# Four picks of the next step between the two tiles' products, features in three places, products in one buffer

### What is the reference?

```python
e = jnp.stack([tbl_0[ids[:, 0]], ..., tbl_26[ids[:, 26]]], axis=1)   # (2048, 27, 128); tables of 1000 to 125000 rows
interactions = jnp.einsum('bfd,bgd->bfg', e, e).reshape(B, 27 * 27)
z = jnp.concatenate([bottom_mlp_out, interactions[:, TRIL_IDX]], axis=1)   # the 351 pairs i > j
h = jnp.concatenate([z, bottom_mlp_out], axis=1)                           # (2048, 607)
h = jnp.maximum(h @ W_top1 + b_top1, 0.0)   # 512
h = jnp.maximum(h @ W_top2 + b_top2, 0.0)   # 256
y = h @ W_top3
```

### What was edited?

In the order, the first four picks of step s + 1 stand in step s, between the turns of its second tile and mixed with layer 1 of the unit before. Layer 2 and the output of a unit come one step later than they did. So that those picks can be written while the second tile's features are still to be read, `features` has three places: the first tile uses place 0, the second tile places 1 and 2 in turn by step. The products have one buffer instead of two, and three of the six staging places for tables move to the third place of `features`. In step 1 the feature that was gathered is picked instead, so two gathers go and one pick comes. VectorE makes its one-hots in the new order.

```diff
--- before.py
+++ after.py
@@ -40,7 +40,7 @@
 PARTS = [(0, 112), (112, PICK_PART)]
 PICKED = [f for f in range(FEATURES) if ROWS[f] == PICK_ROWS][:NP]
 
-GATHERED_TOO = range(1, 6)
+GATHERED_TOO = range(2, 6)
 GATHERED = [f for f in range(FEATURES) if f not in PICKED] + PICKED[:1]
 SLOTS = GATHERED + PICKED[1:]
 NG = len(GATHERED)
@@ -52,6 +52,17 @@
 
 def picks_of(s):
     return range(1 if s in GATHERED_TOO else 0, NP)
+
+
+
+AHEAD = 4
+
+
+def slot(tile):
+
+
+    s, t = divmod(tile, TILES)
+    return t * (1 + s % 2)
 
 
 HALVES = 2
@@ -108,35 +119,39 @@
     return [("prod", tile, u) for u in range(USES)]
 
 
-def layers(unit):
-    return [("h1", unit, n) for n in range(NC1)] + [("h2", unit, n) for n in range(NC2)]
-
-
-def woven(a, b, every):
-
-    out, a, b = [], list(a), list(b)
-    while a or b:
-        out, a = out + a[:every], a[every:]
-        out, b = out + b[:1], b[1:]
-    return out
+def h1(unit):
+    return [("h1", unit, n) for n in range(NC1)] if unit >= 0 else []
+
+
+def h2(unit):
+    return [("h2", unit, n) for n in range(NC2)] if unit >= 0 else []
+
+
+def y(unit):
+    return [("y", unit, 0)] if unit >= 0 else []
+
+
+def picks(s):
+    return [("pick", s, n) for n in picks_of(s)] if s < STEPS else []
 
 
 def step_order(s):
 
 
     t = TILES * s
-    p = [("pick", s, n) for n in picks_of(s)]
+    p, q = picks(s), picks(s + 1)[:AHEAD]
     a, b = turns(t), turns(t + 1)
     if s == 0:
-        return (p[:4] + a[:2] + p[4:6] + a[2:4] + p[6:9] + a[4:] + p[9:] + woven(prods_of(t), b, 1)
-                + prods_of(t + 1))
-    h, y = layers(s - 1), [("y", s - 1, 0)]
-    out = p[:3] + a[:2] + p[3:6] + a[2:4] + p[6:8] + a[4:] + p[8:] + b[:1] + prods_of(t)
+        return (p[:4] + a[:2] + p[4:6] + a[2:4] + p[6:9] + a[4:] + p[9:] + b[:1] + prods_of(t)
+                + q[:1] + b[1:2] + q[1:2] + b[2:3] + q[2:3] + b[3:4] + b[4:] + q[3:] + prods_of(t + 1))
+    p, l1, l2 = p[AHEAD:], h1(s - 1), h2(s - 2)
+    first = p[:1] + a[:1] + p[1:2] + a[1:2] + p[2:3] + a[2:3] + l2[:1] + p[3:4] + a[3:4] + a[4:] + p[4:] + l2[1:]
+    first += prods_of(t)[:2] + y(s - 2) + prods_of(t)[2:]
     if s < STEPS - 1:
-        return (out + h[:1] + b[1:2] + h[1:2] + b[2:3] + h[2:4] + b[3:] + h[4:] + prods_of(t + 1)[:2] + y
-                + prods_of(t + 1)[2:])
-    out += h[:1] + b[1:] + h[1:2] + prods_of(t + 1) + h[2:4] + [("last", 0, 0)] + h[4:] + y
-    return out + [("last", c, 0) for c in range(1, KC1)] + layers(s)[NC1:] + [("y", s, 0)]
+        return (first + q[:1] + l1[:1] + b[:1] + q[1:2] + l1[1:2] + b[1:2] + q[2:3] + l1[2:3] + b[2:3] + l1[3:]
+                + b[3:] + q[3:] + prods_of(t + 1))
+    return (first + l1[:1] + b[:2] + l1[1:2] + b[2:] + prods_of(t + 1) + l1[2:] + [("last", 0, 0)] + h2(s - 1)
+            + y(s - 1) + [("last", c, 0) for c in range(1, KC1)] + h2(s) + y(s))
 
 
 ORDER = [step_order(s) for s in range(STEPS)]
@@ -173,11 +188,11 @@
 
         gids = sb("gids", [128, STEPS, TILES * NG], i32)
         rows = sb("rows", [128, ROW_SLOTS, TURN_WIDTH * DIM], fp32)
-        features = sb("features", [128, TILES, GROUPS, FEATURES, QUADS], fp32)
+        features = sb("features", [128, 1 + TILES, GROUPS, FEATURES, QUADS], fp32)
         pids = sb("pids", [128, PIDS_RING, STEP], i32)
         onehot = sb("onehot", [128, ONEHOT_RING, STEP], f32r)
         halves = sb("halves", [128, NP, PICK_CHUNKS, HALVES, DIM], f32r)
-        products = [sb(f"products{n}", [128, QUADS, FEATURES, GROUPS], fp32) for n in range(2)]
+        products = sb("products", [128, QUADS, FEATURES, GROUPS], fp32)
 
         x1 = sb("x1", [128, KC1, UNIT], fp32)
         x1_half = [sb(f"x1_half{h}", [128, KC1, UNIT], f32r) for h in range(HALVES)]
@@ -200,9 +215,10 @@
 
 
         table_size = PICK_CHUNKS * DIM
-        per_buffer = STAGES // 2
-        staged = [products[n // per_buffer][:, :, :, :].rearrange("p g j m -> p (g j m)")
-                  [:, n % per_buffer * table_size:(n % per_buffer + 1) * table_size]
+        per_place = STAGES // 2
+        stage_places = [products[:, :, :, :].rearrange("p g j m -> p (g j m)"),
+                        features[:, TILES, :, :, :].rearrange("p m f g -> p (m f g)")]
+        staged = [stage_places[n // per_place][:, n % per_place * table_size:(n % per_place + 1) * table_size]
                   .rearrange("p (c d) -> p c d", d=DIM) for n in range(STAGES)]
 
         w1_staged = [hid1[:, n * HIDDEN1 // UNIT:(n + 1) * HIDDEN1 // UNIT, :].rearrange("p a b -> p (a b)")
@@ -269,7 +285,7 @@
 
             for g in quads:
                 dst = scratch[tile % TILES, g, 0:FEATURES * FEATURES, :].rearrange("(i j) m -> i j m", i=FEATURES)
-                queue.dma_start(dst, products[tile % 2][g:PROD_ROWS:QUADS, g, :, :]).then_inc(written, 16)
+                queue.dma_start(dst, products[g:PROD_ROWS:QUADS, g, :, :]).then_inc(written, 16)
 
         def wait_written(queue, tile):
 
@@ -414,8 +430,13 @@
                     act.wait_ge(weights_loaded, 16 * WEIGHT_LOADS)
                     act.wait_ge(w1_split, KC1)
                 if what == "pick":
-                    dst = features[:, :, :, NG - 1 + n, :].rearrange("d t m g -> d (t m) g")
-                    nc.scalar.copy(dst, bank[:, 0:STEP].rearrange("d (g x) -> d x g", g=QUADS)).then_inc(shared_free, 1)
+                    if (s, n) == PICKS[NP]:
+
+                        act.wait_ge(low_ready, NP)
+                    second = slot(TILES * s + 1)
+                    dst = features[:, 0:second + 1:second, :, NG - 1 + n, :]
+                    nc.scalar.copy(dst, bank[:, 0:STEP].rearrange("d (g t m) -> d t m g", g=QUADS, t=TILES)
+                                   ).then_inc(shared_free, 1)
 
                     if NP <= PICK_PLACE[s, n] + PIDS_RING < len(PICKS):
                         load_pids(PICK_PLACE[s, n] + PIDS_RING)
@@ -435,20 +456,20 @@
                 q = tile * TURNS + i
                 act.wait_ge(turned_full, q + 1)
                 width = turn_width(tile, i)
-                dst = features[:, tile % TILES, :, TURN_WIDTH * i:TURN_WIDTH * i + width, :]
+                dst = features[:, slot(tile), :, TURN_WIDTH * i:TURN_WIDTH * i + width, :]
                 nc.scalar.copy(dst, turned[q % 2][:, 0:width, :].rearrange("d f (g m) -> d m f g", g=QUADS)
                                ).then_inc(turned_free, 1)
 
             def copy_products(tile, u):
                 q = tile * USES + u
-                if u == 0 and tile < 2:
-
-                    act.wait_ge(low_ready, max(n for n in range(NP) if STAGE[n] // per_buffer == tile) + 1)
-                elif u == 0 and tile >= 2:
-                    act.wait_ge(scratch_written, (tile - 1) * (16 * QUADS))
+                if u == 0 and tile == 0:
+
+                    act.wait_ge(low_ready, max(n for n in range(NP) if STAGE[n] < per_place) + 1)
+                elif u == 0:
+                    act.wait_ge(scratch_written, tile * (16 * QUADS))
                 act.wait_ge(prods_full, q + 1)
                 m0 = GROUPS_PER_USE * u
-                nc.scalar.copy(products[tile % 2][0:PROD_ROWS, :, :, m0:m0 + GROUPS_PER_USE],
+                nc.scalar.copy(products[0:PROD_ROWS, :, :, m0:m0 + GROUPS_PER_USE],
                                prods[q % 2][0:PROD_ROWS, :, 0:PROD_ROWS].rearrange("p m (j g) -> p g j m", g=QUADS)
                                ).then_inc(prods_free, 1)
 
@@ -466,7 +487,7 @@
             high_half(1)
             for g in FIRST_PIDS[3:]:
                 load_pids(g)
-            for s, order in enumerate(ORDER):
+            for order in ORDER:
                 for item in order:
                     if item[0] == "turn":
                         copy_turned(*item[1:])
@@ -477,7 +498,7 @@
                             copy_last_h1()
                     else:
                         copy_shared(item)
-                        if item[0] == "pick" and s == 0 and item[2] + 2 < NP:
+                        if item[:2] == ("pick", 0) and item[2] + 2 < NP:
                             high_half(item[2] + 2)
                         if item == ("pick", 0, NP - 1):
                             load_weights()
@@ -569,26 +590,30 @@
                                             ids[0:PICK_PART, :],
                                             row_id[0:PICK_PART, c:c + 1], None, ALU.is_equal).then_inc(onehot_ready, 1)
 
-            for s in range(STEPS):
-                if s == 0:
-                    ahead = ONEHOT_RING - PICK_CHUNKS
-                    make_onehots(0, 0)
-                    make_onehots(0, 1, range(ahead))
-                    low_half(0)
-                    low_half(1)
-                    for n in range(1, NP):
-                        make_onehots(0, n, range(ahead if n == 1 else 0, PICK_CHUNKS))
-                        if n + 1 not in WHOLE and n + 1 < NP:
-                            low_half(n + 1)
-                    for n in WHOLE:
-                        low_half(n)
-                    split_w1()
```

(30 more changed lines are left out.)

### What did one profiled run look like?

How to read it: one execution, slowest core, us unless ns; L and a number is a source line. 1 busy time by engine, 2 the same in 40 slices (tenths; PEclk the granted TensorE clock), 3 DMA queues, 4 the chain that set the end, 5 groups by cost and what they waited for, 6 DMA issues and landing times.

```text
span 395.6 us, 7988 instructions
## 1 busy us (share of the span) xinstructions
PE 366.3 (93%) x3034; PEld 352.0 (89%) x3034; DVE 230.3 (58%) x707; ACT 159.8 (40%) x286; POOL 273.7 (69%) x293
## 2 busy tenths in 40 slices
PE   0879979999999989998999989999899999999986
PEld 0768869998999979998999979999899999999975
DVE  4799748950599018960499107970489505992120
ACT  2344243445423534345432534335333354225522
POOL 3777777777777777777777777777777777774020
PEclk9999999999999999999999999999999999999999
DMA  8996375634256343644255342643345342631220
GB/s 184 277 268 171 102 203 122 153 91 112 65 141 132 84 105 78 155 101 115 62 139 127 78 118 63 163 108 106 71 123 133 92 111 65 158 86 44 68 57 0
DMA packets 50073, 45.79 MB, mean 116 GB/s; under 512 B 30667, under 2 KB 41952, under 8 KB 50036
## 3 DMA queue, kind: packets, MB, share of 16 engines
q0 software_dynamic: 9152, 18.75, 19.6%
q1 hardware_dynamic: 29124, 16.18, 15.7%
q10 hardware_dynamic: 11760, 10.36, 11.0%
HBM read 39.27 MB, written 5.98 MB: 114 GB/s over the span
## 4 chain that ended last, share of the span: by engine, by line
POOL 43%; PE 39%; issue 14%; DMA 3%; ACT 1%; DVE 0%; POOLq 0%
POOL rows L315 43%; PE shared L626 14%; PE prods L709 11%; PE shared L660 4%; PE shared L638 4%; PE turned L693 3%; PE prods L638 1%; DMA rows<-in_tbl,gids 1%; DMA gids<-in_gather_ids 1%; PE shared L682 1%; DVE hid L552 0%; ACT hid L429 0%; ACT features L439 0%; ACT hid L423 0%; ACT hid L432 0%
## 5 line engine op out<-in xcount | busy, mean ns | idle before, releaser
L315 POOL DMA_INDIRECT rows<-in_tbl,gids x282 | 270.4, 959 | 90.4 <-issue 85.0
L568 DVE TENSOR_SCALAR onehot<-pids,row_id 125x256 fp32r<-125x256 int32 x552 | 172.0, 388 | 17.4 <-PE shared L626 12.6
L626 PE MATMUL shared<-onehot,halves 125*128 125x256 f32 x1152 | 151.6, 289 | 14.2 <-DVE halves L495 10.6
L626 PEld LDWEIGHTS shared<-onehot,halves 125*128 125x128 f32 x1152 | 143.5, 193 | 17.3 <-issue 11.2
L709 PEld LDWEIGHTS prods<-features 128*108 128x108 f32 x1024 | 100.2, 175 | 4.6 <-issue 2.9
L709 PE MATMUL prods<-features 128*108 128x108 f32 x1024 | 101.8, 259 | 1.7 <-ACT features L439 0.7
L451 ACT COPY products<-prods 108x864 f32<-108x864 f32 x64 | 56.2, 879 | 51.5 <-PE prods L709 51.5
L418 ACT COPY features<-shared 128x256 f32<-128x256 f32 x75 | 27.9, 373 | 114.3 <-PE shared L626 104.1
L548 DVE TENSOR_SCALAR hid<-hid,w_sb 128x256 f32<-128x256 f32 x8 | 3.2, 395 | 108.4 <-ACT hid L429 108.4
L693 PE MATMUL turned<-ident,rows 128*128 128x128 f32 x282 | 41.6, 275 | 9.0 <-DMA rows<-in_tbl,gids 8.7
L638 PE MATMUL shared<-x_half,w_half 128*128 128x256 f32 (+1 forms) x336 | 45.3, 287 | 0.0
(11 more groups left out here) (28 smaller groups left out, 82.1 us busy)
## 6 DMA issues: line engine op xcount, KB each, us to landing
pids<-in_pick_ids ACTq DMA_DIRECT2D x69, 128.0 KB
scratch<-products SPq DMA_DIRECT2D x62, 91.1 KB
rows<-in_tbl,gids POOLq DMA_INDIRECT x282
products<-in_tbl SPq DMA_DIRECT2D x10, 448.0 KB
x<-scratch SPq DMA_DIRECT2D x47, 52.0 KB
x<-in_bottom_t SPq DMA_DIRECT2D x8, 128.0 KB, 3.0
x<-scratch SPq DMA_DIRECT2D x47, 6.5 KB
hid<-in_w_pairs SPq DMA_DIRECT2D x3, 234.0 KB
```

The source lines that it names most:

```text
L315: pool.indirect_dma_start(rows[:, q % ROW_SLOTS, j * DIM:(j + 1) * DIM], None, tables[f][:, :], bass.IndirectOffsetOnAxis(ap=gids[:, s, t ...
L568: nc.vector.tensor_scalar(onehot[0:PICK_PART, w % ONEHOT_RING, :], ids[0:PICK_PART, :], row_id[0:PICK_PART, c:c + 1], None, ALU.is_equal). ...
L626: last = nc.tensor.matmul(dst, halves[0:PICK_PART, n, c, half, :], onehot[0:PICK_PART, (g * PICK_CHUNKS + c) % ONEHOT_RING, :], start=(hal ...
```

### What were the times without the change?

| | |
|---|---|
| time, median of 3 runs (lowest to highest) | 396.25 us (396.2 to 397.3) |
| profiled execution: its time | 397.47 us |
| profiled execution: its span | 395.6 us |
| TensorE (PE) busy | 366.3 us, 93% |
| GpSimd (POOL) busy | 273.7 us, 69% |
| VectorE (DVE) busy | 230.3 us, 58% |
| ScalarE (ACT) busy | 159.8 us, 40% |

### What was predicted before the run?

TensorE alone would end at 388.5 us (395.6 - 8.7 + 1.6), but the last gather bounds the kernel: last products at 363 plus a 27.2 us tail is 390.2 us of span; with 0.3 and 0.65 us more, 391.1 us, range 389.0 to 394.0.

### Faster or slower?

The kernel needs nearly the same time, 0.39% less.

| | before | after |
|---|---|---|
| time, median (lowest to highest) | 396.19 us (395.45 to 397.81) | 394.89 us (393.75 to 395.93) |
| ratio to before, 95% interval | | 0.9961 [0.9947, 0.9975] |
| profiled execution: its time | 397.47 us | 394.0 us |
| profiled execution: its span | 395.6 us | 392.1 us |
| TensorE busy | 366.3 us | 365.6 us |

The kernel became 1.3 us faster, 0.4%, where 5.1 us were forecast. The two profiled executions lie further apart, 3.5 us of span, since the one before was 1.3 us slower than its median and the one after 0.9 us faster than its.

What follows compares the result with a forecast made beforehand.

Steps and rivals of the forecast that it cites:

- the price of the single products buffer: Products buffer, every tile: some 18 us of other work between uses, so at most 0.3 us together with VectorE's one-hots.
- its strongest rival: Single products buffer or late one-hots hold TensorE about 0.7 us in each of 15 tiles: 399 us; slower by over 0.3%, chance 0.06.
- the sum: Whole kernel by TensorE alone: 395.6 us less 8.7 us of waits plus 1.6 us of added work, 388.5 us of span.
- TensorE's own end: End of the kernel if TensorE alone set it: 388.5 us of span.
- The second limit: Kernel's end: last gather lands by 362.4 us, last products start about 363, unshortened 27.2 us tail follows: 390.2 us span.
- The step from span to time: Whole run: its time stands 0.65 us over the span, so 390.2 us of span gives 391.1 us.
- The rows that carried the gathers' pace: GpSimd's gathers: profile rows giving one issue every 1.26 us; two fewer move the last issue from 361.3 to 358.8 us.

### Why was the prediction wrong?

The time was forecast at 391.1 us (389.0 to 394.0) and came out at 394.9 us, just above the range; the direction was right and a quarter of the gain came.

**The main cause of the outcome: a new 7.5 us wait of TensorE in step 0, and a low clock behind it.** The step that failed is the price of the single products buffer. The prediction said that it "has some 18 us of other work between two uses" and allowed no more than 0.3 us for it and the one-hots together; it cost 7.5 us of waiting and 2.4 us of slow work behind it. The 18 us hold in the later steps, which have no such wait, and fail in step 0. There four picks and the second tile's transposes, about 9 us (52 to 61 us), stand between the two tiles' products, and the write to the scratch in HBM, which frees the buffer, was issued at 65.6 us, 12 us after its data were ready. SyncE issues in order, and ahead of the write stand the loads of `w_pairs`, a part of layer 1's weights, each waiting for VectorE's work on w1; the change puts that work behind the one-hots of step 1's first picks. None of it was looked at: I read which engines share the buffer, but not what stands in front of its release in the queue, nor that the diff moved `split_w1`. With two buffers the second tile's copies waited for no write at all (the `tile >= 2` in the diff). The prediction did name the single buffer as its strongest rival, but as 0.7 us in each of 15 tiles; it was one wait in one tile.

Two runs show it. With the write alone moved in front of those loads the wait was gone, with one buffer, and the kernel took 392.0 us. With the splits of w1 alone put back in front of the one-hots, the products' wait went and the first pick of step 1 waited 5.0 us for its one-hots instead (392.7 us).

**The clock was left out of the sum.** Behind the 7.5 us wait the granted clock was 0.54 and 32 product multiplications took 5.6 us instead of 3.2. With 68 useless transposes in the wait, and the wait itself as long as before, the kernel took 392.4 us instead of 394.9 us: 2.5 us were the clock's.

**What TensorE saved was more than forecast, and that was luck.** The sum took back 8.7 us, all that TensorE waited for gathers, and put TensorE's own end at 388.5 us of span. Without its new wait the changed kernel would have ended, by TensorE alone, at 392.1 - 7.5 - 2.4 = 382.2 us, an estimate from its profile: 6.3 us better, of which up to 2.2 us can be the two executions, which stand that much apart from their medians. Had the sum been right in this, the new wait would have made the kernel slower than before, 388.5 + 9.9 = 398.4 us of span against 395.6. Part of the surplus can be seen in single steps. Measured from the first pick behind the products of step 3 to the first behind those of step 5, a step took (288.93 - 198.37) / 2 = 45.3 us before and (290.76 - 204.66) / 2 = 43.05 us after, 2.2 us less, where the waits for gathers listed there before are 1.5 us a step. The next step has no wait for a gather in the list of either kernel, and still went from 46.1 us (288.93 to 334.99) to 44.7 us (290.76 to 335.45) for the same 390 multiplications. So the new order saves something besides the waits for gathers; which of its pauses went isn't parted here. From the chain of the kernel before:

```profile
198.37 5.76 PE shared L626 x48
...
288.93 5.77 PE shared L626 x48
```

and from the timeline of the changed kernel:

```profile
204.66 2.15 PE L651 MATMUL shared<-onehot,halves 125*128 125x256 f32 x16
...
290.76 2.15 PE L651 MATMUL shared<-onehot,halves 125*128 125x256 f32 x16
...
335.45 2.15 PE L651 MATMUL shared<-onehot,halves 125*128 125x256 f32 x16
```

**The second limit was right, and it is what that surplus ran into.** The prediction had the last gather as the limit, with the last products at 363 us and 27.2 us behind them. With the write in front and the splits of w1 spread between one-hots, so that neither early wait is left, the kernel took 393.1 us, its chain was gathers for 81% (61.3% busy, 19.9% issue), and of the 9.9 us only about 2 came off the time; with two gathers more and one pick less the kernel with the write in front went from 392.0 to 395.4 us. Missing in the forecast was that TensorE stands idle before those last products: their 64 multiplications then take 8.6 us instead of 6.3. With 32 useless transposes there as well they took 6.3 us, started at 363.4 us with 27.5 us behind them, and the kernel took 391.7 us, 0.6 us from the forecast. That kernel, with no early wait in step 0 or 1 and full clock at both ends, is what the forecast had in effect assumed. By the medians the 3.8 us of the miss are thus 1.8 us for the early waits and the clock behind them (2.9 us by the run with only the write moved), some 1.4 us for the clock behind the last wait, and 0.6 us left over; the spread of the runs leaves these sizes rough.

**The step from span to time.** The sum adds 0.65 us to a span. Every execution here takes 1.8 to 1.9 us more than its span (397.47 us for 395.6 before, 394.0 us for 392.1 after); 0.65 us was right for the kernel before only because its profiled execution was 1.3 us slower than the median. In the changed kernel the median stands 2.8 us above the profiled span.

The rows that carried the gathers' pace held: the last of 280 gathers is issued 4 us earlier than the last of 282 in these two traces, of which two gathers at 1.25 us explain 2.5 and the earlier first gather 0.9. The forecast had 2.5 us.

Left open: how much of each run's spread (6 us with only the write moved) is the clock behind the last wait and how much the pace of the gathers; one profile for each kernel doesn't part them. In the profiled executions with 280 gathers the last one was issued anywhere from 357.3 to 360.3 us.

### What carries over to other kernels?

When a change halves a buffer, ask for every use, the first ones above all, when the transfer that frees it can be issued: list what stands ahead of it in the issuing queue and what each of those entries waits for. When a diff moves a block of work on one engine, look for queues of other engines that wait for it in order. And when an engine is freed of its waits, work out the next limit before counting the gain: here TensorE's side fell to an estimated 382 us of span, and with the early waits gone the gathers held the profiled executions at 391.

### What did the runs show of the hardware?

A wait of TensorE could cost more than its length. Behind 7.5 us of idling the granted clock was 0.54 and 32 multiplications took 5.6 us against 3.2. In the profile with neither early wait, 2.2 us of waiting at the last gathers and 0.6 us more before the products went ahead of 64 multiplications that took 8.6 us against 6.3, with a granted clock of 0.71 there (361 to 370 us):

```profile
361.00:370.00 9.00, 8.69 (x66) 8.69 (x67) 1.20 (x6) 2.92 (x6) 0.00 (x0) 0.71 0.10 16
```

Not every such wait did: in the kernel before, 1.96 us for a gather and 0.67 us before the products of step 0's second tile were followed by 64 multiplications in 6.33 us, at a granted clock of 1.00.

Transposes whose results nobody uses kept the clock at 1.00 in both places where they were put into a wait. In step 0 they made the kernel 2.5 us faster; at the end they cost nothing, and the gain of 1.4 us lies within the spread.

The waits listed for one cause did not tell what the new order would save: 1.5 us a step were listed for gathers in two steps that became 2.2 us shorter, and a step with none listed became 1.4 us shorter. The distance between the same point of two steps measures it.
